# Five expert tiles fetched ahead, four result buffers, and an expert table made in six pieces

### What does this kernel compute?

```python
h = tok(x, ...)                                  # patches: layernorm, matmul, layernorm, position, cls row
h = concatenate([h, txt(x_txt, t0, t1, t2, w0, w1, w2)], axis=1)   # text: embedding of three buckets
h = h + attn(layernorm(h), A_log, D_param, W_B, W_C, W_delta, b_delta)
h = h + ffn(layernorm(h), router_w, expert_bias, w1, w3, w2, sw1, sw3, sw2)

# attn, over t:  state = exp(d_t * A) * state + (d_t * x_t) * B_t ;  y_t = state . C_t + D_param * x_t

def ffn(x, ...):                                 # HID = 512, E = 8 routed, NSH = 2 shared, TOPK = 2
    def _ffn(x, w1, w2, w3):
        return silu(x @ w1.T) * (x @ w3.T) @ w2.T
    shared = sum(_ffn(xf, sw1[i], sw2[i], sw3[i]) for i in range(2))
    logits = xf @ router_w.T + expert_bias
    rw, sel = top_k(logits, 2)
    rw = softmax(rw)
    combine = einsum('tk,tke->te', rw, one_hot(sel, E))
    out = sum(combine[:, e, None] * _ffn(xf, w1[e], w2[e], w3[e]) for e in range(8))
    return out + shared
```

### What was edited?

Four parts. (1) `xg` gets 6 buffers and five fetches are issued at once and kept ahead. (2) `ry` gets 4 buffers. (3) The table is made in six pieces, one after each of the last six gate items of the shared experts in place of all after them; the experts' numbers come out in the second piece and release the weight loads then, and the rows to fetch come out in the last piece under a semaphore of their own. (4) The router scores of a segment, which stood behind its last x2 transpose, are made at the end of the next segment's scan (step 31), and the x2 transposes take a shorter stretch of steps.

```diff
 WBUF = 3
+XBUF = 6
+YBUF = 4
...
-BEHIND = {"ytrans": (6, 8), "norm2": (8, 13), "second": (10, 16), "up": (15, 30), "gate": (16, 31), "mix": (17, 32)}
+BEHIND = {"ytrans": (6, 8), "norm2": (8, 13), "second": (10, 14), "logits": (31, 32), "up": (15, 30), "gate": (16, 31), "mix": (17, 32)}
-     "delta": (14, 16), "ytrans": (6, 8), "norm2": (10, 13), "second": (12, 16), "up": (15, 30), "gate": (16, 31), "mix": (17, 32),
+     "delta": (14, 16), "ytrans": (6, 8), "norm2": (10, 13), "second": (12, 16), "logits": (31, 32), "up": (15, 30), "gate": (16, 31), "mix": (17, 32),
...
-         ("rank1", 1), ("hidden", 12), ("tables", 1), ("down_last", 3), ("first_tile", 1), ("down_last", 1)]
+         ("rank1", 1), *[("hidden", 2), ("tables", 1)] * 6, ("down_last", 3), ("first_tile", 1), ("down_last", 1)]
...
-            out["second"] = [("x2trans", p, k) for k in range(nk)] + [("logits", p)]
+            out["second"] = [("x2trans", p, k) for k in range(nk)]
+            out["logits"] = [("logits", p)]
...
-        xg = sb("xg", [P, 3, DR], where=route_mem)
+        xg = sb("xg", [P, XBUF, DR], where=route_mem)
-        ry = sb("ry", [P, 2, D], where=route_mem)
+        ry = sb("ry", [P, YBUF, D], where=route_mem)
...
-                    a["out"], bass.IndirectOffsetOnAxis(ap=aim[:, j:j + 1], axis=0), ry[:, j % 2, :], None,
+                    a["out"], bass.IndirectOffsetOnAxis(ap=aim[:, j:j + 1], axis=0), ry[:, j % YBUF, :], None,
...
-            pool.wait_ge(experts_ready, 1)
+            pool.wait_ge(fetch_ready, 1)
...
             def fetch_tile(j):
-                if j >= 3:
-                    pool.wait_ge(xgt_full, j - 2)
-                    pool.wait_ge(share_ready, j - 2)
-                    pool.wait_ge(aim_ready, j - 2)
+                if j >= XBUF:
+                    pool.wait_ge(xgt_full, j - XBUF + 1)
+                    pool.wait_ge(share_ready, j - XBUF + 1)
+                    pool.wait_ge(aim_ready, j - XBUF + 1)
                 pool.indirect_dma_start(
-                    xg[:, j % 3, :], None, sorted_x, bass.IndirectOffsetOnAxis(ap=fetch[:, j:j + 1], axis=0),
-                    bounds_check=BLANKS + P - 1, oob_is_err=False).then_inc(xg_in[j % 3], 16)
-
-            fetch_tile(0)
-            fetch_tile(1)
+                    xg[:, j % XBUF, :], None, sorted_x, bass.IndirectOffsetOnAxis(ap=fetch[:, j:j + 1], axis=0),
+                    bounds_check=BLANKS + P - 1, oob_is_err=False).then_inc(xg_in[j % XBUF], 16)
+
+            for j in range(XBUF - 1):
+                fetch_tile(j)
             pool.wait_ge(h_out, 16 * 2 * B)
 
             def tile(j):
-                pool.wait_ge(xg_in[j % 3], 16 * (j // 3 + 1))
-                nc.gpsimd.tensor_copy(aim[:, j:j + 1], xg[:, j % 3, D:D + 1]).then_inc(aim_ready, 1)
-                if j + 2 < RT:
-                    fetch_tile(j + 2)
+                pool.wait_ge(xg_in[j % XBUF], 16 * (j // XBUF + 1))
+                nc.gpsimd.tensor_copy(aim[:, j:j + 1], xg[:, j % XBUF, D:D + 1]).then_inc(aim_ready, 1)
+                if j + XBUF - 1 < RT:
+                    fetch_tile(j + XBUF - 1)
                 if j:
                     put(j - 1)
 
             def finish(j):
                 put(j - 1)
-                for i in range(j, min(j + 2, RT)):
-                    pool.wait_ge(xg_in[i % 3], 16 * (i // 3 + 1))
+                for i in range(j, min(j + XBUF - 1, RT)):
+                    pool.wait_ge(xg_in[i % XBUF], 16 * (i // XBUF + 1))
...
+                        pe_has_read(act, ("logits", s - 1))
...
-                if y >= 2:
-                    act.wait_ge(y_out, 16 * (y - 1))
-                nc.scalar.activation(ry[:, y % 2, :], psum[:, 7, 0:D], ACT.Identity,
+                if y >= YBUF:
+                    act.wait_ge(y_out, 16 * (y - YBUF + 1))
+                nc.scalar.activation(ry[:, y % YBUF, :], psum[:, 7, 0:D], ACT.Identity,
...
-            def find_rows():
+            def find_rows(part):
...
+                if part == 0:
+                    v.tensor_tensor(offset[:, :], end1, start0, ALU.subtract)
+                    link(v.tensor_tensor(turn[:, :], start1, end0, ALU.subtract))
+                    link(v.tensor_tensor(etiles[:, :], offset[:, :], turn[:, :], ALU.subtract))
+                    link(v.tensor_tensor(over[:, :, :], etiles[:, :].unsqueeze(2).to_broadcast([P, E, CT]),
+                                         tile_marks[:, :, :], ALU.is_gt))
+                    link(v.tensor_reduce(etiles[:, :], over[:, :, :], AX.X, ALU.add))
+                    link(v.tensor_tensor_scan(eend[:, :], ones[:, 0:E], etiles[:, :], 0.0, ALU.mult, ALU.add))
+                elif part == 1:
+                    v.tensor_copy(tile_count[:, :], eend[0:1, E - 1:E])
+                    link(v.tensor_tensor(past[:, :, :], tile_ids[:, :, :], eend[:, :].unsqueeze(1).to_broadcast([P, RT, E]),
+                                         ALU.is_ge))
+                    link(v.tensor_reduce(tile_code[:, :], past[:, :, :], AX.X, ALU.add))
+                    link(v.tensor_scalar(tile_code[:, :], tile_code[:, :], float(E - 1), None, ALU.min))
+                    v.tensor_copy(tile_expert[:, :], tile_code[0:1, :]).then_inc(experts_ready, 1)
+                elif part == 2:
+                    dve.wait_ge(experts_ready, 1)
+                    v.tensor_scalar(tile_code[:, :], tile_code[:, :], -1.0, float(E), ALU.mult, ALU.add)
+                    link(v.tensor_tensor(estart[:, :], eend[:, :], etiles[:, :], ALU.subtract))
+                    v.scalar_tensor_tensor(offset[:, :], estart[:, :], -float(P), start0, ALU.mult, ALU.add)
+                    link(v.tensor_tensor(here[:, :, :], tile_ids[:, :, :],
+                                         estart[:, :].unsqueeze(1).to_broadcast([P, RT, E]), ALU.is_ge))
+                    link(v.tensor_tensor(here[:, :, :], here[:, :, :], past[:, :, :], ALU.subtract))
+                    link(v.tensor_tensor(there[:, :, :], here[:, :, :], offset[:, :].unsqueeze(1).to_broadcast([P, RT, E]),
+                                         ALU.mult))
+                elif part == 3:
+                    link(v.tensor_reduce(row_of[:, :], there[:, :, :], AX.X, ALU.add))
+                    link(v.tensor_tensor(there[:, :, :], here[:, :, :], end0.unsqueeze(1).to_broadcast([P, RT, E]), ALU.mult))
+                    link(v.tensor_reduce(row_end[:, :], there[:, :, :], AX.X, ALU.add))
+                    link(v.tensor_tensor(row_of[:, :], row_of[:, :], lines[:, :], ALU.add))
+                elif part == 4:
+                    v.tensor_tensor(there[:, :, :], here[:, :, :], turn[:, :].unsqueeze(1).to_broadcast([P, RT, E]), ALU.mult)
+                    link(v.tensor_tensor(row_end[:, :], row_of[:, :], row_end[:, :], ALU.is_ge))
+                    link(v.tensor_reduce(row_turn[:, :], there[:, :, :], AX.X, ALU.add))
+                    v.tensor_tensor(here[:, :, :], here[:, :, :], end1.unsqueeze(1).to_broadcast([P, RT, E]), ALU.mult)
+                    link(v.tensor_tensor(row_turn[:, :], row_turn[:, :], row_end[:, :], ALU.mult))
+                else:
+                    v.tensor_reduce(row_end[:, :], here[:, :, :], AX.X, ALU.add)
+                    link(v.tensor_tensor(row_of[:, :], row_of[:, :], row_turn[:, :], ALU.add))
+                    link(v.tensor_tensor(row_end[:, :], row_end[:, :], row_of[:, :], ALU.is_gt))
+                    link(v.tensor_scalar(row_of[:, :], row_of[:, :], lines[:, 0:1], -float(BLANKS), ALU.subtract, ALU.add))
+                    link(v.tensor_tensor(row_of[:, :], row_of[:, :], row_end[:, :], ALU.mult))
+                    link(v.tensor_scalar(row_of[:, :], row_of[:, :], lines[:, 0:1], float(BLANKS), ALU.add, ALU.add))
+                    v.tensor_copy(fetch[:, :], row_of[:, :]).then_inc(fetch_ready, 1)
```

More of the change, by code:

```diff
@@ L191, in schedule @@
         "down": [("down", last - 1, k) for k in range(2, KT)], "first_tile": [("first_tile",)],
-        "rank0": [("rank", 0)], "choose1": [("choose", 1)], "rank1": [("rank", 1)], "tables": [("tables",)],
+        "rank0": [("rank", 0)], "choose1": [("choose", 1)], "rank1": [("rank", 1)], "tables": [("tables", n) for n in range(6)],
         "hidden": [(x, last, j) for j in range(NSH * KH) for x in ("up", "gate")],
@@ L350, in embed_scan_moe @@
         rgT = sb("rgT", [P, 2, KH, P], where=route_mem)
-        ry = sb("ry", [P, 2, D], where=route_mem)
+        ry = sb("ry", [P, YBUF, D], where=route_mem)
         aim = sb("aim", [P, RT], I32, route_mem)
         share = sb("share", [P, 2, RT], where=route_mem)
-        used = 3 * DR + 2 * KD * P + 4 * HID + 2 * D + 3 * RT
+        used = XBUF * DR + 2 * KD * P + 4 * HID + YBUF * D + 3 * RT
         shared_size = KD * NSH * HID * 2 + KH * NSH * D + (NSH * KH + KD + 2) * TXT
@@ L428, in embed_scan_moe @@
         experts_ready = sem("experts_ready")
+        fetch_ready = sem("fetch_ready")
         scattered = [sem("scattered0"), sem("scattered1")]
```

(12 more changed lines are left out.)

### Where does the old version spend its time?

How to read it: one execution, slowest core, us unless ns; L and a number is a source line. 1 busy time by engine, 2 the same in 40 slices (tenths; PEclk the granted TensorE clock), 3 DMA queues, 4 the chain that set the end, 5 groups by cost and what they waited for, 6 DMA issues and landing times.

```text
span 731.2 us, 10293 instructions
## 1 busy us (share of the span) xinstructions
PE 621.4 (85%) x3124; PEld 418.9 (57%) x3124; DVE 399.6 (55%) x771; ACT 262.8 (36%) x548; POOL 404.0 (55%) x387
## 2 busy tenths in 40 slices
PE   3763977887899998999699899568999999998992
PEld 2521524542444644336333564468998999897991
DVE  4347687899667996899969754601111211111110
ACT  0356446545545455553445121011222222222220
POOL 3117668665956655685658367523455545553552
PEclk9975676898599996999799999879999999999997
DMA  6035764223151332417100084446887888777782
GB/s 161 1 85 99 183 210 88 67 61 85 21 113 25 77 76 31 103 29 153 35 1 1 1 264 166 159 162 193 234 250 220 227 232 249 225 224 218 193 243 30
DMA packets 36856, 94.95 MB, mean 130 GB/s; under 512 B 6950, under 2 KB 21926, under 8 KB 31168
## 3 DMA queue, kind: packets, MB, share of 16 engines
q1 hardware_dynamic: 24382, 77.67, 36.9%
q0 software_dynamic: 10592, 15.86, 11.0%
q10 hardware_dynamic: 1826, 0.73, 0.4%
HBM read 65.82 MB, written 12.47 MB: 107 GB/s over the span
## 4 chain that ended last, share of the span: by engine, by line
PE 55%; DMA 10%; DVE 10%; issue 9%; POOL 9%; ACT 5%; SPq 1%; POOLq 0%; DVEq 0%; ACTq 0%
PE psum L941 13%; PE psum L899 13%; PE psum L952 8%; DMA xg<-sorted_x,fetch 5%; POOL sorted_x L679 5%; PE psum L778 4%; PE psum L909 3%; DVE ring L1233 3%; PE psum L762 3%; DVE ring L1216 3%; DMA out<-ry,aim 2%; ACT psum L1012 1%; PE psum L845 1%; POOL ring L645 1%; PE psum L885 1%
## 5 line engine op out<-in xcount | busy, mean ns | idle before, releaser
L645 POOL TENSOR_TENSOR ring<-ring,c_rows 128x512 f32<-128x512 f32 (+1 forms) x144 | 175.2, 1223 | 77.0 <-DVE ring L1233 63.0
L1233 DVE TENSOR_TENSOR_SCAN ring<-psum,after_image,ring 128x512 f32<-128x512 f32 x128 | 163.6, 1279 | 38.4 <-ACT psum L1012 34.9
L941 PEld LDWEIGHTS psum<-xgT,wr 128*128 128x128 f32 x1248 | 146.6, 193 | 2.8 <-ACT xgT L1159 0.7
L941 PE MATMUL psum<-xgT,wr 128*128 128x128 f32 x1248 | 146.8, 276 | 0.5 <-ACT xgT L1159 0.5
L1492 DVE TENSOR_TENSOR rgT<-rsilu,psum 128x512 f32<-128x512 f32 x39 | 26.8, 688 | 182.5 <-PE psum L941 182.5
L627 POOL DMA_INDIRECT out<-ry,aim x39 | 62.0, 1589 | 114.9 <-ACT ry L1151 88.6
L1012 ACT ACTIVATE psum<-repeated,a_neg 128x512 f32<-128x512 f32 (+1 forms) x160 | 97.6, 628 | 35.0 <-DVE ring L1233 34.9
L1216 DVE TENSOR_TENSOR ring<-repeated,psum 128x512 f32<-128x512 f32 x128 | 84.8, 663 | 1.4 <-issue 1.4
L952 PE MATMUL psum<-w2r,rgT 128*128 x312 | 75.5, 385 | 4.6 <-issue 3.0
L899 PE MATMUL psum<-x2T,w1s 128*128 128x512 f32 (+1 forms) x160 | 73.5, 586 | 2.6 <-DVE tanh_h L1354 2.6
L909 PE MATMUL psum<-w2s,gated 128*128 128x256 f32 (+1 forms) x288 | 67.4, 390 | 3.5 <-POOL gated L688 2.5
(11 more groups left out here) (181 smaller groups left out, 682.9 us busy)
## 6 DMA issues: line engine op xcount, KB each, us to landing
wr<-in_w SPq DMA_DIRECT2D x41, 1024.0 KB, 5.5
repeated<-steps_in SPq DMA_DIRECT2D x32, 512.0 KB, 8.4
c_rows<-bc_rows SPq DMA_DIRECT2D x16, 256.0 KB, 3.7
w2r<-in_w SPq DMA_DIRECT2D x8, 512.0 KB, 9.3
out<-h_all SPq DMA_DIRECT2D x4, 512.0 KB
repeated<-steps_in SPq DMA_DIRECT2D x8, 148.0 KB, 3.3
w1s<-in_sw SPq DMA_DIRECT2D x1, 1024.0 KB, 11.2
w3s<-in_sw SPq DMA_DIRECT2D x1, 1024.0 KB, 11.6
```

The costliest lines, as they stand in the source:

```text
L645: nc.gpsimd.tensor_tensor(r, r, c, ALU.mult).then_inc(hc_ready, 1)
L941: last = nc.tensor.matmul(psum[:, bank, m * P:(m + 1) * P], wr[:, j % WBUF, g, k, m * P:(m + 1) * P], xgT[:, j % 2, k, :], start=(k == 0), ...
L1233: v.tensor_tensor_scan(r, decay[i % 2][:, 0:len(js) * WIDTH[s]], r, start, ALU.mult, ALU.add).then_inc(state_ready, 1)
```

### How long did it take before?

| | us |
|---|---|
| time, median of 3 runs | 732.35 (731.25 to 736.26) |
| time of the profiled execution | 733.05 |
| its span | 731.2 |
| mean granted TensorE clock | 0.904 |
| first up pass of a routed tile (L941) starts | 486.4 |
| last put (L627) issued | 721.93 |
| VectorE's work on the table, from and to | 457.21, 468.10 |
| first three weight loads (L595) issued | 469.14 |
| fetches on the chain after 486.5 land | 496.1, 555.3, 628.6, 658.9, 672.2, 684.2 |

### What was predicted before the run?

The prediction took TensorE to set the pace in the routed part, 39 expert tiles at 5.52 us each. From 732.35 us it took 10 for the fetches and 1.5 for quicker scatter landing, giving 720.8 us, range 715 to 728.

### What happened to the run time?

New time over old: 0.9914, so faster.

| | before | after |
|---|---|---|
| median time, us | 733.74 (730.12 to 748.35, 18 runs) | 728.23 (723.16 to 743.26, 18 runs) |
| ratio after / before | | 0.9914, 95% interval 0.9887 to 0.9941 |
| span of the profiled execution, us | 731.2 | 727.8 |
| mean granted TensorE clock | 0.904 | 0.888 |

The kernel became about 6.3 us faster (0.86% of 733.74; 4 to 8 us by the interval), where 11.5 us were forecast. In the kernel after, L945 is the up pass, L956 the down pass, L934 the transposes, L913 the shared down projection, L889 and L890 the router scores, L683 the scatter, L721 the fetch, L631 the put, L1238 the scan.

A forecast was written before the change was run, and what follows sets the result against it.

The forecast's parts named there:

- about a microsecond of small matmuls in the scan, which VectorE paces: Router scores moved within the scan: the forecast counted nothing for this move.
- the second step that failed: Row of puts in the routed part: about 4.8 us each at the median, under TensorE's 5.52 us a tile.
- this way to a slower end: Table pieces or scores delay five segments about 2 us each, puts pace tiles at 6.4 us: about 744 us; slower 0.04.
- most of the 13 us that TensorE lost: Routed part, 39 expert tiles: fetches issued only two tiles ahead land too late; 10 of 13 us taken as won.
- the tail stays: After the last matmul: the time there was forecast not to change.
- six late fetches: Routed part, between 496 and 684 us: fetches behind a put that waited for the put before it, landing too late.
- the table is not on the path: DVE's table work at 457.2 to 468.1 us: the first fetch at 476.52 waited for the scatters instead.
- its earlier weight loads: Three weight loads leave before the last scatters instead of beside them: 1 to 2 us from a quicker landing.

### Why the gain was smaller than predicted

The forecast was 720.8 us (715 to 728), a gain of 11.5; the change brought 728.23 us, ratio 0.9914, a gain of 6.3. The time lies just above the range, and in part by luck: two costs stood at nothing in the sum, two gains came out larger than forecast, and they partly cancelled.

**The main cause of the small gain: the router scores, moved to the end of each segment's scan, made the scan and the choice of experts take 8 us longer, while the stages behind them won 14.1 us (14.0 + 5.4 - 5.3).** The forecast counted nothing for them, as "about a microsecond of small matmuls in the scan, which VectorE paces". That step failed, in size and in kind. The trace of the kernel before already had their size: at 281.10 to 286.9 us the scores of one segment took TensorE 5.8 us at a granted clock of 0.50. In the changed kernel the scores of a segment take TensorE 4.6 us (245.80 to 250.4), the first down item (one tile of the shared experts' down projection, which VectorE then adds), queued right behind them, took 5.72 us in place of 3.72 because the granted clock was 0.71 and then 0.64 in these stretches where it had been 1.00, and VectorE, which takes its items in order, stood for 5.9, 5.7 and 5.8 us at that down item, twice with the next scan and the last time with the choice of experts behind it. A stage that VectorE paces is exposed where VectorE waits.

Moved alone into the kernel before, the scores made it 9.2 us slower (ratio 1.0125, 1.0082 to 1.0168); in the changed kernel with the puts freed of their order, moving them cost 5.7 us (0.9842 against 0.9764). With the puts left in order, putting back the scores alone gave a ratio of 0.9893 against 0.9914, 0.2%, which the intervals do not tell from nothing, though the scan's stage was 10.1 us shorter: there the part after the last up pass was 4.5 us longer (28.2 against 23.7), so that the row of puts, the second step that failed (below), took back about half of it. How much the scores cost the change as it stands is therefore less sure than how much they cost without that row.

In every trace with the scores at the end and the down items at step 0, the scan up to the choice of experts took 366.0 to 368.9 us, in every one without 358.8 to 360.0. The forecast named this way to a slower end, 2 us in each segment, but gave it the place of a remote case. With the down items moved three steps later the stage took 363.1 us, so 3 to 6 us of the cost were VectorE's standing at that item.

The move also gave something back. Counted over the 144 scan instructions of the kernel, the changed one was 8.4 us behind at the 94th and 4.2 behind at the 97th, which starts at 294.4 us in the kernel before; between them lies the old place of that segment's scores, at 281.10 to 286.9. At the old place in the next segment the delay fell from 10.3 to 6.4 us. In the changed kernel with the scores put back it stayed at 0.4 to 0.5 us over both. So each of these borders cost about 6 us, and each old place, once empty, returned about 4.

**The fetches: right on TensorE, wrong at the end.** The forecast said that five fetches in flight remove most of the 13 us that TensorE lost. They removed 14.0: the up passes follow every 5.52 us, 212.4 us in all against 226.4. But it also said that the puts, at 3.9 + 0.9 = 4.8 us each, stay below TensorE's 5.52, and that the tail stays. That step failed too. The puts followed one another every 5.67 us on average ((718.61 - 503.22) / 38), because their landing was 4.6 us in the median, not 3.9, and up to 7.0; each waits for the one before, and the 0.9 us between a landing and the next put held. Before, a slow put held up the next fetch and so TensorE; the median of 3.9 came from a row in which no put but the last went out more than 1.7 us after its tile was scaled. Of the six late fetches that the forecast put down to the puts, the first had another cause: the one that landed at 496.1 stood behind GpSimd's wait of 11.34 us for the stores of `h_all` into `out`. Now the delay is kept as a lag of the puts, 8.7 us at the last one against 3.3, and 5.3 us of the 14.0 came back after the last up pass. With the buffers alone the kernel took 729.07 us (ratio 0.9930, 0.9891 to 0.9970): 5.1 us won where the forecast had 10. With four separate targets and no order among the puts, the changed kernel's ratio was 0.9842 in place of 0.9914, 5.3 us less, and the part after the last up pass took 16.0 us in place of 23.7. Four result buffers absorb single slow puts for TensorE, not for the end.

**The table and the weight loads: right in kind, and sized too small.** The forecast said that the table is not on the path but that its earlier weight loads free the landing of the last scatters, 1 to 2 us. The wait for the scatters fell from 6.5 to 2.4 us, and from the last scatter to the first up pass it was 16.4 us before and 11.0 after. With the buffers alone, where the three weight loads were issued beside the last scatter, the wait was 6.4 us again, and in the kernel before with the scores moved alone, where the loads came after the first fetch, it was 2.4: the neighbourhood of the 3 MB of weights is what counts. As time it is less sure: the changed kernel with the scores put back (0.9893) and the buffers alone (0.9930) differ by 2.7 us, within the intervals. The pieces themselves fitted between the gates as forecast: from the choice of experts to the last scatter it took 60.7 us against 61.6.

By the traces, then, -14.0 + 5.3 for the routed part, -5.4 up to it, +8.0 for the scan and the choice, and +2.6 before the first scan, where no instruction changed and the eight traces lie between 48.4 and 54.0 us: -3.5 us, the difference of the two spans (731.2 and 727.8) to within 0.1. The +2.6 may be chance, as the kernel before has the lowest of the eight.

**Left open.** Why puts land more slowly in the kernels with five fetches ahead and the puts in order (medians 4.1 to 4.6 us, against 3.9 with the puts freed; means 4.4 to 4.8 against 4.1 and 4.4), and why the lag reached 13.0 us when only the scores were put back, was not settled.

The Trainium skill, in TensorE: Matmul & The Clock Gate, Part 1, says that the engine's default state is throttled and that activity releases it, between 1.2 and 2.4 GHz. The traces agree on the levels: a down item took 3.72 us at a granted clock of 1.00, which is 2.4 GHz, and 6.68 us in the kernel with the scores moved alone, where the stretch from 249 to 255 us had 0.50, which is 1.2 GHz; the 5.72 us of the changed kernel lie between, with 0.64 on average. In these traces the clock fell with no idle time in TensorE's rows, during the matmuls of 8 columns.

The Trainium skill, in DMA: Bandwidth & Descriptors, Rules for kernel authors, says that an accumulating DMA reads its destination and writes it later, so that another one to the same bytes has to wait for its semaphore. No run here shows what happens without that wait; the free puts had a target each.

### What carries over to other kernels?

Price an item that is moved not by its own work alone but by what stands behind it in each in-order queue: here 4.6 us of tiny matmuls right ahead of a product that the pacing engine takes next cost that engine a wait of 5.7 to 5.9 us, as the product ran at the lower clock besides. Read its cost from where it stands now before moving it. When deeper buffers take a wait off the busiest engine, look at the row that caused the wait: if its mean pace (here 5.67 us a put) is above that engine's (5.52), a part of the gain is paid back at the end (5.3 of 14.0 us), and its landing has to be priced with a queue in front of it. Look for bulk loads issued beside small transfers that something waits for; here they made the wait 6.4 to 6.5 us in place of 2.4 to 2.7.

### What did the runs show of the hardware?

The granted clock of TensorE fell from 1.00 to 0.71 within a stretch of 4.7 us in which its rows show it busy throughout, with matmuls of 128x8, and the next 16 wide ones, at 0.64, took 2.0 us longer than at 1.00. The first fetch waited 6.4 to 6.5 us for the last scatters where three weight loads of 1 MB were issued beside them (two traces; DMA share 0.96 during the wait in the kernel before), and 2.4 to 2.7 us where they were issued earlier or later (six traces; DMA share 0.16 in the changed kernel). The landing of a put took 3.5 to 7.5 us in the traces with the puts in order, 4.0 to 4.8 in the mean by kernel.
